# A bidirectional selective scan with a routed feed-forward gate: SiLU moved to step 12, load and set-up order changed

**Profile.** One profiled execution on the slowest core, in us unless ns is written; L12 is line 12 of the kernel. 1 busy time (PEld: TensorE's weight loads), 2 busy tenths in 40 slices (PEclk: granted clock), 3 DMA queues, 4 the chain that ended last, 5 costly groups with the idle time before them and its releaser, 6 DMA issues. The chain is left out here.

```text
span 3323.8 us, 47833 instructions
## 1 busy us (share of the span) xinstructions
PE 2553.0 (77%) x15542; PEld 2043.0 (61%) x15542; DVE 3116.9 (94%) x2059; ACT 2867.6 (86%) x5338; POOL 3008.9 (91%) x1422
## 2 busy tenths in 40 slices
PE   7777777877778777777777778777777777877776
PEld 5566556666556666566666566666666665666665
DVE  3899999999999999999999999999999999999999
ACT  4889888889888889888888888898889888888985
POOL 2889999989999989999989999989999989999997
PEclk9998999998999988999988999988999888999888
DMA  5433334433244433344433444433444333344331
GB/s 156 144 123 116 108 120 123 126 119 118 97 132 124 128 118 112 106 125 128 126 110 108 126 119 128 119 112 100 131 125 129 118 105 114 122 126 126 107 115 51
DMA packets 273358, 394.09 MB, mean 119 GB/s; under 512 B 45003, under 2 KB 119508, under 8 KB 273108
## 3 DMA queue, kind: packets, MB, share of 16 engines
q1 hardware_dynamic: 273108, 391.03, 38.9%
HBM read 348.98 MB, written 25.18 MB: 113 GB/s over the span
## 5 line engine op out<-in xcount | busy, mean ns | idle before, releaser
L474 POOL TENSOR_TENSOR bx<-dx,b_sb 128x1024 f32<-128x1024 f32 x640 | 1514.9, 2390 | 53.9 <-DVE hs L849 53.7
L849 DVE TENSOR_TENSOR_SCAN hs<-decay,bx 128x1024 f32<-128x1024 f32 x640 | 1456.1, 2280 | 40.1 <-issue 15.9
L1079 PE MATMUL y<-ident,hc 128*128 128x128 f32 x8192 | 1134.1, 289 | 61.2 <-DVE hc L827 36.8
L1079 PEld LDWEIGHTS y<-ident,hc 128*128 128x128 f32 x8192 | 1015.0, 150 | 183.4 <-DVE hc L827 91.5
L462 POOL TENSOR_TENSOR hc<-hs,c_sb 128x1024 f32<-128x1024 f32 x416 | 984.1, 2379 | 11.1 <-DVE hs L849 11.1
L849 DVE TENSOR_TENSOR_SCAN hs<-decay_sb,decay 128x1024 f32<-128x1024 f32 x384 | 864.5, 2272 | 44.1 <-ACT decay_sb L744 38.4
L744 ACT ACTIVATE decay<-delta,rate 128x512 f32<-128x512 f32 (+1 forms) x1280 | 824.5, 682 | 39.3 <-DVE hs L849 38.9
L827 DVE TENSOR_TENSOR hc<-hs,c 128x1024 f32<-128x1024 f32 x608 | 728.5, 1198 | 34.2 <-PE c L1062 25.1
L585 ACT ACTIVATE dxb<-dxT,btok 128x256 f32<-128x256 f32 x1536 | 651.0, 497 | 0.0
L1054 PE MATMUL decay<-ident,dxb 128*128 128x128 f32 x3072 | 443.7, 292 | 228.1 <-DVE hs L849 219.4
L1054 PEld LDWEIGHTS decay<-ident,dxb 128*128 128x128 f32 x3072 | 367.5, 149 | 338.1 <-issue 250.0
(11 more groups left out here) (126 smaller groups left out, 2324.5 us busy)
## 6 DMA issues: line engine op xcount, KB each, us to landing
b_sb<-b_scratch SPq DMA_DIRECT2D x640, 256.0 KB, 3.2
c_sb<-b_scratch SPq DMA_DIRECT2D x416, 256.0 KB, 3.6
xin<-in_L_attn_x_dram SPq DMA_DIRECT2D x32, 512.0 KB, 5.7
w_sb<-in_L_ffn_W_dram SPq DMA_DIRECT2D x32, 512.0 KB, 3.9
w2o_sb<-w2o_scratch SPq DMA_DIRECT2D x32, 512.0 KB
xres<-in_L_attn_x_dram SPq DMA_DIRECT2D x32, 512.0 KB, 5.3
out_dram<-og SPq DMA_DIRECT2D x32, 512.0 KB, 4.3
dbc<-high SPq DMA_DIRECT2D x64, 128.0 KB, 2.3
```

What stands on the lines that cost most here:

```text
L474: nc.gpsimd.tensor_tensor(bx[:, i % RING, :, :], dx[:, g, :, :], b_sb[:, i % BRING, :].unsqueeze(1).broadcast_to([P, DT, T]), ALU.mult).th ...
L849: V.tensor_tensor_scan(hs[:, s % HSLOTS, :, :].rearrange("p k t -> p (k t)")[:, u], factor.rearrange("p k t -> p (k t)")[:, u], data.rearr ...
L1079: ins = M(yps[:, c, k * P:(k + 1) * P], hc[:, s % RING, k, c * P:(c + 1) * P], ident[:, :], start=False, stop=(s == ADDED[-1]), is_transpo ...
```

**Old kernel.**

- median of 3 runs: 3325.81 us (3325.57 to 3326.33)
- the profiled execution: 3325.57 us
- its span: 3323.8 us, mean granted TensorE clock 0.911
- busy DVE / POOL / ACT / PE: 3116.9 (94%) / 3008.9 (91%) / 2867.6 (86%) / 2553.0 us (77%)
- first two of 40 slices, DVE in tenths: 3, 8; then 9 in all
- DVE `hs`, scan with `bx` from POOL: x640, 1456.1 us, 2280 ns each
- DVE `hs`, scan with turned input: x384, 864.5 us, 2272 ns each

**Task.**

```python
def _selective_scan(x, x_proj_w, dt_proj_w, dt_proj_b, A_log, Dp):
    A = -jnp.exp(A_log)
    dbc = jnp.einsum('bld,nd->bln', x, x_proj_w)
    delta, Bm, Cm = jnp.split(dbc, [DT_RANK, DT_RANK + D_STATE], axis=-1)   # 32, 16, 16
    delta = jax.nn.softplus(jnp.einsum('blr,dr->bld', delta, dt_proj_w) + dt_proj_b)
    deltaA = jnp.exp(delta[..., None] * A)
    BX = delta[..., None] * Bm[:, :, None, :] * x[..., None]
    _, hs = jax.lax.associative_scan(comb, (deltaA, BX), axis=1)            # h = a*h + b
    y = jnp.einsum('blds,bls->bld', hs, Cm)
    return y + Dp * x
...
xn = _layernorm(x, axis=-1)
s = scan(xn) + scan_b(xn[:, ::-1])[:, ::-1]
# router: last token -> gelu(. @ Wp1 + bp1) @ Wp2 + bp2 -> argmax -> expert
h = gelu(xn @ w1[sel] + b1[sel]);  out = (h @ w2[sel] + b2[sel]) @ Wo + bo
x = x + s * silu(xn + 0.3 * out)
```

**Change tried.** Five things are reordered. SiLU moves from step 31 to step 12 of its row, and behind it the table of exp and ln is loaded again. The first scaling of `dxT` in a row moves from step 1 to step 0. On SyncE the loads of C go out beside the loads of B, by the index of the B load; the row's stores and expert loads stay with B of step 10, and the load of the row after next and `move_bc`, which moves the projections (`dbc`) of the next row, go from step 14 to B of step 16. In the set-up, the first `W2` and `Wo` are loaded ahead of the delta weights, and the zeroing of their tile comes last on GpSimd. Also there, the exp of the router comes behind the first softplus, and the GELU of row 0 ahead of the first decay.

```diff
-    Y_OUT, Y_RESIDUAL = 1, 5
+    SILU, Y_OUT, Y_RESIDUAL = 12, 1, 5
...
-    TURNED, SCALED_AT, TURN_LEAD = (5, 6, 8, 9, 11, 13, 14, 15, 22, 24, 28, 30), (1, 2, 3, 4, 5, 7, 9, 10, 17, 19, 23, 25), 3
+    TURNED, SCALED_AT, TURN_LEAD = (5, 6, 8, 9, 11, 13, 14, 15, 22, 24, 28, 30), (0, 2, 3, 4, 5, 7, 9, 10, 17, 19, 23, 25), 3
@@ sync, set-up @@
+            sp.dma_start(w2_in[0][:, :, :], w2_v[0]).then_inc(s_w2[0], 16)
+            sp.dma_start(wo_sb[:, :, :], wo.rearrange("(k p) n -> p k n", p=P)).then_inc(s_wo, 16)
             sp.wait_ge(s_dtz, 1)
             for g, w in enumerate((dtw_f, dtw_b)):
...
-            sp.dma_start(w2_in[0][:, :, :], w2_v[0]).then_inc(s_w2[0], 16)
-            sp.dma_start(wo_sb[:, :, :], wo.rearrange("(k p) n -> p k n", p=P)).then_inc(s_wo, 16)
@@ sync, body of a row @@
-                for s in range(STEPS):
-                    if s in POOL_B:
-                        j = on_bx(s) + BRING - 1
-                        if j < NBX:
-                            load_b(row, par, j)
-                        elif not last:
-                            load_b(row + 1, 1 - par, j - NBX)
-                    if s - C_LAG in POOL_C:
-                        i = on_pool(s - C_LAG) + C_AHEAD
-                        if i < NPC:
-                            load_c(row, par, i)
-                        elif not last:
-                            load_c(row + 1, 1 - par, i - NPC)
-                    if s == 10:
+                for i in range(NBX):
+                    j = i + BRING - 1
+                    if j < NBX:
+                        load_b(row, par, j)
+                    elif not last:
+                        load_b(row + 1, 1 - par, j - NBX)
+                    for s in POOL_C:
+                        ahead = POOL_C.index(s) + C_AHEAD
+                        if on_bx(s) == i and ahead < NPC:
+                            load_c(row, par, ahead)
+                        elif on_bx(s) == i and not last:
+                            load_c(row + 1, 1 - par, ahead - NPC)
+                    if POOL_B[i] == 10:
...
-                    if s == 14 and not last:
+                    if POOL_B[i] == 16 and not last:
                         if not second_last:
                             load_x(row + 2)
                         move_bc(row + 1, 1 - par)
@@ gpsimd, set-up @@
-            nc.gpsimd.memset(dtw_raw[:, :, :, :], 0.0).then_inc(s_dtz, 1)
             nc.gpsimd.memset(ident[:, :], 0.0).then_inc(s_ident0, 1)
...
+            nc.gpsimd.memset(dtw_raw[:, :, :, :], 0.0).then_inc(s_dtz, 1)
@@ scalar, set-up @@
-            act.wait_ge(s_rv, 6)
-            A(lexp[:, :], router_ps[0:NB, 384:384 + NE], ACT.Exp, bias=lneg[:, :], accum_out=lsum[:, :]).then_inc(s_ra, 1)
             exp_abs(0, 0)
             log_one_plus(0, 0)
             square(0, 0)
             ratio(0, 0)
+            act.wait_ge(s_rv, 6)
+            A(lexp[:, :], router_ps[0:NB, 384:384 + NE], ACT.Exp, bias=lneg[:, :], accum_out=lsum[:, :]).then_inc(s_ra, 1)
...
             copy_dxT(0, 1)
+            gelu(0)
+            act.preload_act_table_set(exp_ln)
...
             make_decay(0, 0, 1)
-            gelu(0)
-            act.preload_act_table_set(exp_ln)
@@ scalar, body of a row @@
                     front(row, par, s + STEPS)
-                    if s == GELU:
-                        silu(row)
                     if not last:
                         front(row + 1, 1 - par, s)
                     if s == GELU and not last:
+                        act.preload_act_table_set(exp_ln)
+                    if s == SILU:
+                        silu(row)
                         act.preload_act_table_set(exp_ln)
```

**After the run.** Change in run time: +0.55%.

The kernel after takes 3343.64 us (median of 6 runs, 3342.19 to 3350.79) against 3326.48 us before (6 runs): ratio 1.0055, 95% interval 1.0042 to 1.0067. It is 17 us slower. The profiled execution took 3348.41 us, so its trace shows a little more loss than the median does.

The account below looks back on a forecast made before the run. VectorE, busy 94% of the span, was taken to bound the rows; gains at step 31 and cost at step 12 summed to -0.2 to +0.3 us per row, -6 to +9 us over 31 rows: 3325 us, 8 in 10 between 3298 and 3352.

Parts of the forecast that it names:

- `dbc` lands just in time: Behind a load of C and 512 KB of x, `dbc` lands at 1041 to 1044; TensorE needs it at 1043.96.
- `dbc` late in every row: Strongest way to the slower side (slower: 0.36): landing 1.5 us late holds TensorE, then ScalarE and VectorE; about 3371 us.
- The gain at step 31: ScalarE loses a table load and SiLU, 2.3 us in all; the row gains 0.6 to 1.1 us.
- the wait behind the block: VectorE's 0.62 us lost right after the block at step 31 comes back.
- the earlier products with the expert's weights: After step 31 loses SiLU, these products start 2.3 us earlier, which may return up to 0.5 us more.
- The cost at step 12: ScalarE gains 3.6 us; step 15's decay is late for VectorE, costing 0.9 us per row; ScalarE catches up afterwards.
- The price of the table loads: On ScalarE at steps 31 and 12, each table load was counted as 1.28 us; one load per row is new.
- the wait for `decay_sb` in the backward half: Largest named wait, 37.1 us in all, away from both places where the change acts; left out of the sum.
- The set-up: Before the rows, the set-up gains and loses a microsecond or two.

**Why the prediction of no change missed: dbc landed behind x.**

The forecast was 3325 us, around no change, and the kernel came out at 3343.64 us, ratio 1.0055. That lies inside the range given, on the slower side.

**The main cause.** In the new order the small transfer of the next row's projections (`dbc`, four parts of 128 KB) is issued right behind the 512 KB load of x. Its `high` parts then take 5.6 us (median) to land instead of 2.3, and the last part to go out takes 7.0 us (mean) instead of 2.4. TensorE needs it in the middle of the row and works in order, ScalarE waits for TensorE's result, and decays that VectorE scans with stand behind that on ScalarE. In the kernel after this makes a mean row 101.71 us, against 101.05 before. Issuing `dbc` ahead of x, at the same place in the order, brings the rows to 101.00 us and the kernel from 3343.64 to 3326.18 us. With only the order of the transfers changed, the same swap brings 3398.32 us down to 3327.00 us.

The Trainium skill, page "DMA: Bandwidth & Descriptors", section "Queues, rings and completion order", says that all transfers issued by SyncE share one row of rings, and that each DMA engine consumes the descriptors of a ring in order. By that rule the descriptors of `dbc`, however few, are taken up behind those of the x ahead of it. For `dbc` the runs agree: with only the order of the transfers changed, it lands in 5.4 us behind x and in 3.1 us ahead of it. The rule does not account for x itself: ahead of `dbc` it lands in 7.4 us, against 5.7 us in the kernel before, where the next transfer goes out 7 us behind it. Why x landed later with `dbc` close behind it stays open.

**The step that failed was that `dbc` lands just in time.** The forecast read the release right: `dbc` goes out when GpSimd has done the third of three products with C (`hc`) in a row, at 1036.4 us of the trace before. It saw x ahead of `dbc`. It estimated the landing at 1041 to 1044 us, so 4.6 to 7.6 us behind the release, against a need at 1043.96, and entered zero into the sum. Measured, the last part lands 9.9 us behind that release with only the order of the transfers changed, and 10.1 us in the kernel after. The landing was sized too short, and even as it stood, its late end touched the need, which is no zero. With the order changed alone, the last part goes out 47.3 us into the row and lands 6.7 us later, at 54.05, against a need at 51.6. TensorE's product starts at 54.19, 2.6 us late, and the row is 2.5 us longer. "`dbc` late in every row" was named as the strongest way to a slower kernel, at 1.5 us per row and 3371 us. The mechanism was that one. In the whole change its size was 0.7 us per row, about half of it at step 18. The last part then lands between 50.2 and 53.2 us into the row, and the scan of step 18 waits in 16 of 28 rows.

**What the sum also lacked: the two parts act on each other.** The forecast took SiLU's place and the order of transfers as separate terms, and took the release of `dbc` from the trace before, where SiLU still stands at step 31. But GpSimd waits early in each row for the variance terms that ScalarE makes behind the SiLU and GELU block. GpSimd's wait in one row before, and in one row after:

```profile
1004.95 0.20 POOL L488 TENSOR_TENSOR nwt<-rsq,nvar 128x4 f32<-128x4 f32 x1 [5.73 <-ACT rsq L541]
```

```profile
1013.75 0.20 POOL L487 TENSOR_TENSOR nwt<-rsq,nvar 128x4 f32<-128x4 f32 x1 [3.30 <-ACT rsq L540]
```

With SiLU (1.06 us) and its table load (1.28 us) gone from step 31, GpSimd runs 2.4 us earlier through the row. So the `hc` that lets `dbc` go ends at 41.8 us into the row instead of 44.2, and the last part of `dbc` is issued at 44.8 us instead of 47.3. That turns a loss of 2.6 us at step 18 into one of 0.34 us. Within the new order, moving SiLU is worth 58 us (3401.71 with SiLU at step 31, 3343.64 at step 12). In the old order it is worth 3 us.

**The gain at step 31 lay in its range, by another split.** Forecast were 0.6 us for the wait behind the block and up to 0.5 us from the earlier products with the expert's weights. VectorE lost 0.52 us at step 2 before, and that went. With it went 0.25 us at step 12, which came from GpSimd and which the forecast did not have. With SiLU alone moved, VectorE's waits for the expert's products fell only from 14.6 to 10.4 us in all, 0.1 us per row. In the last row, where VectorE has no statistics of a next row to fill the gap, the wait at step 2 was 2.45 us, and its loss makes that row 3 us shorter.

**The cost at step 12 was right.** Forecast 0.9 us for the decay of step 15, measured 0.91 us; steps 16 to 19 lose nothing behind it, so ScalarE made up the rest of its block, as said. With SiLU alone moved, VectorE's other waits also shifted by 0.1 to 0.2 us either way, and in all cost and gain cancel in a mean row (101.00 against 101.05 us), and the kernel takes 3323.44 us, ratio 0.9989.

The price of the table loads came from the rows and held: each takes 1.28 us and the next instruction starts at once. The page "ScalarE: Activation LUTs" of the Trainium skill, section "What ACT_TABLE_LOAD costs", gives 1283 ns for the load, as here, and 1380 ns of draining on top, which is not seen here: in one row of the kernel after, the instruction ahead ends at 1044.89, the load starts at 1044.91 and ends at 1046.19, and SiLU starts at 1046.20. Here the measured 1.28 us decides.

**Leaving out the wait for `decay_sb` in the backward half was right.** This was VectorE's largest named wait before, 37.1 us in all, and the forecast let it stand unchanged. VectorE lost 1.22 us per row for it at step 22 before and 1.32 us after.

**The set-up was given a microsecond or two either way.** Its share is small and its cause not settled. With the swap of `dbc` and x the whole change takes 3326.18 us and SiLU alone 3323.44 us. The two were measured on two chips, on which the kernel before took 3326.90 and 3326.50 us. Their rows are equally long, and 2.1 us of the 2.7 us lie ahead of row 1 in the profiles. Putting the GELU of row 0 back moved the first scan from 84.3 to 79.6 us without making the kernel faster (3344.25 us).

**What to carry to other kernels.**

When transfers are reordered, look for small ones with a consumer in the same stretch. Write down for each when it can go out at the latest, what stands ahead of it in the queue, and when it is needed. If the sum touches the need, count the loss in every iteration, and put the small urgent transfer ahead of the large one that nobody waits for. Terms of a sum that run through a shared engine are not separate: relief in one place can move the wait that gates another by microseconds, here 58 us worth over the kernel. A wait in an in-order engine can cost elsewhere: the scan that waited belonged to the current row, the late data to the next.

**What the runs showed of the hardware.**

Two transfers on one queue both changed their landing times when they were swapped. `dbc` behind 512 KB took 5.4 us, ahead of it 3.1 us. The 512 KB of x ahead of four parts of `dbc` took 7.4 us, behind them 4.1 us, and 5.7 us where `dbc` followed only 7 us later. So the large transfer was the slower one too where the small ones followed at once; the other loads around it stood in another order as well, and the cause is not shown. Behind `dbc`, x also went out 4 us later, so its 4.1 us are not the swap alone.

The kernels in which `dbc` lands late also varied more from run to run. The kernel after spread over 8.6 us (6 runs). With the new order of transfers alone, four runs lay between 3393.46 and 3411.01 us. With `dbc` ahead of x in that kernel, ten runs lay between 3323.10 and 3329.44 us, and 13 runs of the kernel before beside those four between 3324.23 and 3328.83 us.
